# A second expert matrix split on TensorE, pick expansion over 64 partitions, and half of the low parts on VectorE

### What does this kernel compute?

```python
def _L0_ffn_ref(x, w_q, keys, expert_down, expert_up, norm_w):
    xn = _rmsnorm(x, norm_w)
    q = (xn @ w_q.T).reshape(b, t, H, 2, DK)
    sim1 = jnp.einsum('bthd,hkd->bthk', q[..., 0, :], keys[:, :, 0, :])
    sim2 = jnp.einsum('bthd,hkd->bthk', q[..., 1, :], keys[:, :, 1, :])
    s1, i1 = jax.lax.top_k(sim1, K)
    s2, i2 = jax.lax.top_k(sim2, K)
    ...
    fs, pk = jax.lax.top_k(all_sc, K)
    fi = jnp.take_along_axis(all_idx, pk, axis=-1)
    wd = expert_down[fi]
    wu = expert_up[fi]
    hidden = jax.nn.gelu(jnp.einsum('btd,bthkd->bthk', xn, wd), approximate=False)
    hidden = hidden * jax.nn.relu(fs)
    return jnp.einsum('bthk,bthkd->btd', hidden, wu)
x = x + _L0_xattn_ref(_layernorm(x, axis=-1), ctx_1024, ctx_1024, w_q, w_k, w_v, 1)
x = x + _L0_ffn_ref(_layernorm(x, axis=-1), ffn_w_q, ffn_keys, expert_down, expert_up, norm_w)
```

### Which lines change?

- The high and low parts of the second expert matrix are no longer made by ScalarE and VectorE from SBUF. TensorE copies a pair of blocks into a PSUM bank (an f32 matmul by an identity that carries the scale), ScalarE copies the high part out, TensorE subtracts it, ScalarE copies the low part out: two pairs in each slot of pass 1, from slot 5 on.
- The pick expansion takes a matmul over 64 partitions and 32 columns for each token tile, in place of one over 128 partitions and 64 columns; each tile has its own PSUM bank, and the weighted one-hots are half as large, without zeros.
- The first one-hots of a pass are built in slot 6, before in slot 7.
- The low part of odd pairs is subtracted and converted by VectorE in one instruction; TensorE's subtraction and ScalarE's copy remain for even pairs.
- The norm weights' column is made by transposes on TensorE, before by a load of its own; the second x is loaded later, and one memset is gone.

```diff
-    UP_AT = {3: (0, 1), 4: (2, 3), 6: (4, 5), 7: (6, 7)}
+    UP_FROM = 5
...
-    LOW_UP = {5: (0, 1, 2, 3), 8: (4, 5), 9: (6, 7)}
-    HOT_AT = (7, 8, 9, 10, 11, 12, 13, 14)
+    HOT_AT = (6, 8, 9, 10, 11, 12, 13, 14)
...
-        weights_t = sb("weights_t", [P, P, 2, NT, 2], F16)
+        weights_t = sb("weights_t", [P, P, 2, 2], F16)
...
-        hot_b = sb("hot_b", [P, 2, GT, 2, NT * NE], F16)
+        hot_b = sb("hot_b", [P, 2, GT, 2, NE], F16)
...
+        ident_up = w_hi[:, 1].rearrange("p e t -> p (e t)").bitcast(F32)[:, 0:P]
...
+        def pairs_at(k):
+            return [u for u in (2 * (k - UP_FROM), 2 * (k - UP_FROM) + 1) if 0 <= u < NPAIR]
+        def pair_bank(u):
+            return bank[u % 4][:].rearrange("p (e d) -> p e d", d=D)
...
-            load_x(1)
             weight(wv[:], halves(attn_wv), wv_loaded)
+            weight(norm_row, norm_w.partition_broadcast(P), norm_loaded)
             kv = ffn_keys.rearrange("(g h) k s c -> (h k) s g c", h=2)
             for s in range(2):
                 weight(keys_in[:, s], kv[:, s], keys_loaded)
             weight(ffn_wq_in, ffn_wq.rearrange("(g p) d -> p g d", p=P), keys_loaded)
-            sp.dma_start(norm_col, norm_w.rearrange("(a p) -> p a", p=P),
-                         allow_slow_non_contiguous=True).then_inc(keys_loaded, 16)
-            weight(norm_row, norm_w.partition_broadcast(P), norm_loaded)
+            load_x(1)
...
-            st.add(nc.gpsimd.memset(weights_t[:].rearrange("p c q t e -> p (c q t e)"), 0.0))
...
-                act.wait_ge(low_made, n + 1)
+                act.wait_ge(low_made, n // 2 + 1)
                 after(act, up_done, n + 1 - WBUF)
                 nc.scalar.activation(w_lo[:, n % WBUF].rearrange("p e t -> p (e t)"), h_ps[n % HBUF][:],
-                                     ACT.Copy).then_inc(w_lo_ready, 1)
+                                     ACT.Copy).then_inc(w_lo_even, 1)
...
-                    if lagged(stages, k, LOW_LAG):
+                    if lagged(stages, k, LOW_LAG) and n % 2 == 0:
...
-                            for half in range(2):
-                                at = g * GT + half * HG
+                            for t in range(NT):
                                 s = nc.scalar.activation(
-                                    tiles[:, :, :, at : at + HG],
-                                    s_ps[half][:].rearrange("p (n t j) -> p t j n", t=NT, n=HG), ACT.Copy,
+                                    tiles[:, t, :, g * GT : (g + 1) * GT],
+                                    s_ps[t][:].rearrange("p (n j) -> p j n", n=GT), ACT.Copy,
                                     scale=s_scale[:, 0:1])
                             s.then_inc(s_stored, 1)
...
-                    if it == 1 and k in UP_AT:
-                        for i in UP_AT[k]:
-                            tiles = slice(i * NE // NG, (i + 1) * NE // NG)
-                            act.wait_ge(scales_ready, 1)
-                            nc.scalar.activation(up[:, tiles, 0, :], up_in[:, tiles], ACT.Copy,
-                                                 scale=up_scale).then_inc(up_hi_ready, 1)
+                    if it == 1:
+                        for u in pairs_at(k):
+                            act.wait_ge(up_copied, u + 1)
+                            nc.scalar.activation(up[:, 2 * u : 2 * u + 2, 0, :], pair_bank(u),
+                                                 ACT.Copy).then_inc(up_hi_ready, 1)
+                        for u in pairs_at(k - 1):
+                            act.wait_ge(up_left, u + 1)
+                            nc.scalar.activation(up[:, 2 * u : 2 * u + 2, 1, :], pair_bank(u),
+                                                 ACT.Copy).then_inc(up_lo_ready, 1)
...
-            def low_up(i):
-                tiles = slice(i * NE // NG, (i + 1) * NE // NG)
-                dve.wait_ge(up_hi_ready, i + 1)
-                nc.vector.scalar_tensor_tensor(up[:, tiles, 1, :], up_in[:, tiles], up_scale, up[:, tiles, 0, :],
-                                               ALU.mult, ALU.subtract).then_inc(up_lo_ready, 1)
...
+                st.link(ts(ident_up, ident[:], up_scale, None, ALU.mult))
...
-                runs = [P, GT, 2 * NT, NE]
+                runs = [P, GT, 2, NE]
                 nc.vector.tensor_tensor(
-                    hot_b[:, g % 2].rearrange("p t q (z c) -> p t (q z) c", z=NT),
-                    hot_j[:].unsqueeze(2).to_broadcast(runs),
-                    weights_t[:, cols].rearrange("p t q z e -> p t (q z) e").unsqueeze(3).to_broadcast(
-                        [P, GT, 2 * NT, NE // 2, 2]), ALU.mult).then_inc(hot_ready, 1)
+                    hot_b[:, g % 2], hot_j[:].unsqueeze(2).to_broadcast(runs),
+                    weights_t[:, cols].unsqueeze(3).to_broadcast([P, GT, 2, NE // 2, 2]), ALU.mult).then_inc(hot_ready, 1)
...
+            def low_part(n):
+                dve.wait_ge(w_hi_ready, n + 1)
+                after(dve, up_done, n + 1 - WBUF)
+                nc.vector.tensor_tensor(w_lo[:, n % WBUF].rearrange("p e t -> p (e t)"), h_ps[n % HBUF][:],
+                                        w_hi[:, n % WBUF].rearrange("p e t -> p (e t)"),
+                                        ALU.subtract).then_inc(w_lo_odd, 1)
...
+                    if lagged(stages, k, LOW_LAG) and k % 2:
+                        low_part((it - 2) * NPAIR + k - LOW_LAG)
...
+            def split_up(k):
+                for u in pairs_at(k):
+                    if u == 0:
+                        pe.wait_ge(scales_ready, 1)
+                        pe.wait_ge(down_lo_ready, NE * ND // 4)
+                    after(pe, up_lo_ready, u - 3)
+                    mm(pair_bank(u), ident_up, up_in[:, 2 * u : 2 * u + 2, :], start=True, stop=False,
+                       skip_group_check=True).then_inc(up_copied, 1)
+                for u in pairs_at(k - 1):
+                    pe.wait_ge(up_hi_ready, u + 1)
+                    mm(pair_bank(u), minus16[:], up[:, 2 * u : 2 * u + 2, 0, :], start=False, stop=True,
+                       skip_group_check=True).then_inc(up_left, 1)
...
+            def low_part_done(n):
+                pe.wait_ge(w_lo_odd if n % 2 else w_lo_even, n // 2 + 1)
...
-                        after(pe, w_lo_ready, n - HBUF + 1)
+                        if n >= HBUF:
+                            low_part_done(n - HBUF)
...
-                    if lagged(stages, k, LOW_LAG):
+                    if lagged(stages, k, LOW_LAG) and n % 2 == 0:
                         pe.wait_ge(w_hi_ready, n - LOW_LAG + 1)
                         mm(h_ps[(n - LOW_LAG) % HBUF][:], minus16[:],
                            w_hi[:, (n - LOW_LAG) % WBUF].rearrange("p e t -> p (e t)"),
...
                             for i in range(GT):
-                                o = s_ps[i // HG][:, i % HG * NT * NE : (i % HG + 1) * NT * NE]
                                 for part in range(2):
-                                    m = mm(o, hot_a[:, g % 2, i, :], hot_b[:, g % 2, i, part, :],
-                                           start=(part == 0), stop=(part == 1))
+                                    for t in range(NT):
+                                        rows = slice(t * NPICK, (t + 1) * NPICK)
+                                        m = mm(s_ps[t][:, i * NE : (i + 1) * NE], hot_a[rows, g % 2, i, :],
+                                               hot_b[rows, g % 2, i, part, :], start=(part == 0), stop=(part == 1))
                             m.then_inc(s_filled, 1)
...
+                        if it == 1:
+                            split_up(k)
```

More of the change, by code:

```diff
@@ L53, in cross_attention_and_expert_ffn @@
     GT = 16
-    HG = GT // 2
     NG = P // GT
@@ L194, in cross_attention_and_expert_ffn @@
         norm_loaded = sem("norm_loaded")
+        norm_turned = sem("norm_turned")
         down_loaded = [sem(f"down_loaded{i}") for i in range(NCHUNK)]
@@ L220, in cross_attention_and_expert_ffn @@
         scales_ready = sem("scales_ready")
+        up_copied = sem("up_copied")
         up_hi_ready = sem("up_hi_ready")
+        up_left = sem("up_left")
         up_lo_ready = sem("up_lo_ready")
@@ L255, in cross_attention_and_expert_ffn @@
         low_made = sem("low_made")
-        w_lo_ready = sem("w_lo_ready")
+        w_lo_even = sem("w_lo_even")
+        w_lo_odd = sem("w_lo_odd")
         up_done = sem("up_done")
@@ L460, in body @@
                                 turned[:, 0 : 2 * P].unsqueeze(2).to_broadcast([P, 2 * P, 2]), ACT.Copy)
[L461 to L466, removed]
+                            w = nc.scalar.activation(
+                                weights_t[:],
+                                turned[:, 2 * P : 4 * P].rearrange("p (q t) -> p t q", q=2).unsqueeze(
+                                    3).to_broadcast([P, P, 2, 2]), ACT.Copy)
                             w.then_inc(picks_t_ready, 1)
@@ L504, in body @@
                                 act.wait_ge(keys_turned, 1)
```

(24 more changed lines are left out.)

### What does the profiler show before the change?

One profiled execution on the slowest core, in us unless ns is written; L12 is line 12 of the kernel. 1 busy time (PEld: TensorE's weight loads), 2 busy tenths in 40 slices (PEclk: granted clock), 3 DMA queues, 4 the chain that ended last, 5 costly groups with the idle time before them and its releaser, 6 DMA issues.

```text
span 1210.0 us, 30564 instructions
## 1 busy us (share of the span) xinstructions
PE 1109.4 (92%) x11848; PEld 921.5 (76%) x11848; DVE 1050.9 (87%) x3880; ACT 842.8 (70%) x1664; POOL 4.5 (0%) x20
## 2 busy tenths in 40 slices
PE   4363599999999999999999999999999999998998
PEld 3242378888888888888888888888888888887886
DVE  1899989899898989899898989899898989899822
ACT  2264377777777777777777777777777767776765
POOL 1000000000000000000000000000000000000000
PEclk9776799999999999999999999999999999999999
DMA  9200000000000000000000000000001000000000
GB/s 344 95 1 18 1 19 2 19 11 11 18 2 28 2 28 2 19 11 20 10 2 27 2 27 2 19 10 19 11 1 28 2 19 2 10 2 11 2 11 9
DMA packets 18704, 26.46 MB, mean 22 GB/s; under 512 B 1280, under 2 KB 17536, under 8 KB 17536
## 3 DMA queue, kind: packets, MB, share of 16 engines
q1 hardware_dynamic: 18560, 24.52, 6.1%
HBM read 20.32 MB, written 4.19 MB: 20 GB/s over the span
## 4 chain that ended last, share of the span: by engine, by line
PE 66%; DVE 20%; ACT 7%; issue 6%; POOL 0%; DVEq 0%; ACTq 0%; POOLq 0%
PE bank L1040 21%; PE bank L1022 12%; PE bank L1072 9%; PE bank L1024 6%; PE bank L1153 6%; PE bank L1046 3%; DVE hot_a L823 3%; DVE hot_b L832 2%; PE bank L1110 2%; PE bank L1117 2%; PE bank L1137 2%; DVE top_at L729 2%; ACT bank L434 2%; PE bank L1091 1%; ACT L499 1%
## 5 line engine op out<-in xcount | busy, mean ns | idle before, releaser
L1040 PE MATMUL bank<-z,down_t 128*128 128x256 f16 x3072 | 378.9, 273 | 8.5 <-ACT w_lo L424 8.5
L1022 PE MATMUL bank<-up,w_hi 128*128 128x256 f16 x2048 | 349.2, 273 | 1.8 <-DVEq L866 1.8
L1040 PEld LDWEIGHTS bank<-z,down_t 128*128 128x128 f16 x3072 | 292.5, 98 | 65.4 <-ACT w_lo L424 20.5
L434 ACT ACTIVATE bank<-bank,gelu_scale 128x256 f32<-128x256 f32 x512 | 208.1, 444 | 174.1 <-PE bank L1040 171.8
L1024 PE MATMUL bank<-up,w_lo 128*128 128x256 f16 x1024 | 279.1, 273 | 0.0
L846 DVE TENSOR_TENSOR bank<-bank,s_all 128x512 f32<-128x512 f32 x256 | 177.4, 693 | 86.9 <-ACT bank L434 81.4
L1022 PEld LDWEIGHTS bank<-up,w_hi 128*128 128x128 f16 x2048 | 199.7, 98 | 49.5 <-issue 2.1
L476 ACT ACTIVATE s_all<-bank,s_scale 128x512 f32<-128x512 f32 x256 | 162.1, 684 | 82.2 <-PE bank L1072 81.2
L417 ACT ACTIVATE w_hi<-bank 128x512 f16<-128x512 f32 x256 | 155.1, 606 | 31.5 <-DVE bank L846 31.0
L1072 PE MATMUL bank<-hot_b,hot_a 128*128 128x64 f16 x4096 | 143.5, 194 | 27.1 <-DVE hot_b L832 24.9
L1072 PEld LDWEIGHTS bank<-hot_b,hot_a 128*128 128x128 f16 x4096 | 138.2, 99 | 36.6 <-DVE hot_b L832 34.1
(11 more groups left out here) (124 smaller groups left out, 1005.8 us busy)
## 6 DMA issues: line engine op xcount, KB each, us to landing
x_in<-in_x SPq DMA_DIRECT2D x16, 256.0 KB, 2.8
q_t<-in_ctx SPq DMA_DIRECT2D x16, 256.0 KB, 2.9
s_all<-in_L_ffn_expert_down SPq DMA_DIRECT2D x4, 1024.0 KB, 12.1
s_all<-in_L_ffn_expert_up SPq DMA_DIRECT2D x4, 1024.0 KB, 19.9
out_dram<-x SPq DMA_DIRECT2D x16, 256.0 KB, 2.2
up<-in_L_ffn_w_q SPq DMA_DIRECT2D x1, 2048.0 KB, 11.1
up<-in_L_ffn_keys SPq DMA_DIRECT2D x2, 256.0 KB, 6.1
up<-in_L_xattn_w_q SPq DMA_DIRECT2D x1, 256.0 KB, 3.0
```

Of the source, the lines that this page charges most:

```text
L434: g = nc.scalar.activation(tile, tile, ACT.Gelu, scale=gelu_scale[:, 2 * k + e : 2 * k + e + 1])
L1022: mm(acc[t], w_hi[:, (n - UP_LAG) % WBUF, e, cols], up[:, 2 * j + e, part, :], start=(j == 0 and e == 0 and t == 0 and part == 0), stop=Fa ...
L1040: h = mm(h_ps[n % HBUF][:, e * NTOK : (e + 1) * NTOK], down_t[:, gp, a, j * P : (j + 1) * P], z16[:, (it + 1) % 3, zp, a, :], start=(e == ...
```

### What were the times without the change?

| | |
|---|---|
| time, median of 3 runs | 1213.31 us (1211.32 to 1216.95) |
| the profiled execution's time | 1211.85 us |
| its span | 1210.0 us |
| PE (TensorE matmuls) busy | 1109.4 us, 92% |
| DVE (VectorE) busy | 1050.9 us, 87% |
| ACT (ScalarE) busy | 842.8 us, 70% |
| chain that ended last | PE 66%, DVE 20%, ACT 7%, issue 6% |

### What did the forecast say?

TensorE was taken to bound the kernel from pass 2 on, in pass 1 VectorE where TensorE waits. 1213 - 28 - 9 + 13 = 1189 us, with slightly shorter matmuls 1186 us; range 1160 to 1262 us.

### What happened to the run time?

Faster: a run takes 2.8% less time than it did.

The kernel took 1182.04 us (median of 4 runs, 1177.41 to 1182.40) against 1215.13 us (median of 4, 1211.32 to 1217.32): a ratio of 0.972, 95% interval 0.969 to 0.975, some 33 us less.

What follows compares the result with a forecast made beforehand.

Steps and rivals of the forecast that it cites:

- TensorE bounds the kernel from pass 2 on: From pass 2 on: TensorE busy nine tenths or more, matmuls following each other; VectorE close behind, ScalarE with room.
- the subtractions: Low parts on TensorE: half of 256 subtractions go, 0.22 us each, 128 x 0.22 = 28 us less.
- VectorE's balance: VectorE: 128 low-part instructions of 0.69 us add 88 us, halved weighted one-hots of 1.225 us save 78 us: even.
- pass 1 at 9 us less: Pass 1: VectorE's low parts of the second matrix go, one-hots move a slot earlier; 9 us less.
- the two token tiles of the pick expansion side by side: Pick expansion: 64 matmuls a group stay near 1.1 us; entering and leaving the form costs 0.1 us, 13 us over 128 groups.
- The way to the other side: Pick expansion: tiles don't overlap, 27 ns a matmul, 1.73 us a group, 82 us more, kernel 1258 us; chance of slower 0.27.
- shorter matmuls: Pick expansion: matmuls of 32 columns a little shorter than 64, taking the sum of 1189 to the forecast 1186 us.

### Why was the prediction right?

The main cause of the outcome is that 128 of TensorE's 256 subtractions of the high part are gone, on the engine that sets the time: with all low parts back on TensorE and ScalarE a pass took 67.92 us against 65.83 us with half of them on VectorE, and the kernel 1203.49 us against 1182.04 us, 21 us by the medians and 26.5 us by the traces counted from the same point, the attention's first softmax maximum. The preparation of the expert matrices brought 9.5 us. The kernel gained 34.3 us counted in this way, so what is left of the change, the narrow pick expansion and the earlier one-hots, took back 1.7 us by this sum.

- I had said that TensorE bounds the kernel from pass 2 on, and that the subtractions, 0.22 us each, are worth 28 us. That held: 1.76 us of the 2.09 us per pass are they, and the rest is a shorter wait for ScalarE's low parts, between 380 and 880 us 2.1 us in all against 4.3 us. That 28 and 26.5 us lie so close is in part luck: the twelve full passes gave 12 x 2.09 = 25.1 us, more than forecast for them, and the rest of the kernel only 1.4 us.
- I had called VectorE's balance even, 88 us more for low parts against 78 us less for halved one-hots. The low parts took 87.4 us, but a one-hot of half the size took 692 and not 612 ns, so only 156.8 - 88.6 = 68.2 us came back. Two rows of the kernel before, stretch 600 to 740 us, would have told it, for another f16 tensor operation at both sizes:

```profile
L779 DVE TENSOR_TENSOR hot_a<-hot_a,top_at 128x2048 f16<-128x2048 f16 x2 | 2.5, 1225 | 0.3
...
L785 DVE TENSOR_TENSOR hot_a<-hot_a 128x1024 f16<-128x1024 f16 x2 | 1.4, 691 | 0.1
```

- It cost little, since TensorE is idle for only 0.4 us of a pass after the change. But the margin was smaller than I knew, and the forecast named no way in which VectorE sets the pass. With the one-hots at their old size and the low parts on VectorE the kernel took 1237.96 us, above the kernel before: VectorE's work per pass grew from 63.0 to 67.1 us, and the pass with it, from 65.83 to 69.88 us. VectorE was idle for 2.8 us of a pass in both kernels, so its 96% busy was as full as it got here. So the narrow expansion paid on VectorE, and not on TensorE; without it the best part of the change would have been a loss.
- I had put pass 1 at 9 us less, by VectorE's low parts of the second matrix that stood before the first one-hots, without a sum behind the 9. Counted from the first softmax maximum, the first expert product came 9.5 us earlier. With the old split alone put back 5.5 us of these were lost and TensorE waited 8.5 us for the first one-hots again; the other 4.0 us were not taken apart. So the cause named is shown for 5.5 us, and that the sizes agree so well is partly luck.
- I had the two token tiles of the pick expansion side by side at the price of before, plus 0.1 us for each group of 16 tokens, for going into the form with 64 partitions, 13 us in all. They do overlap: the 64 matmuls of a group take 0.90 us, and 1.61 us when the order keeps neighbours on the same tile, with 1268.29 us for the kernel. I had overrated a group before: 1.09 us was its busy time with the last matmul's tail, and by the distance of starts it took 0.93 us. Going into the form costs 0.10 us more than the usual 0.11 us between starts. In sum the expansion costs TensorE 128 x 0.06 = 8 us.
- The way to the other side that I had named, tiles that don't overlap, at 1.73 us a group and 1258 us, was well priced: the order that keeps neighbours on the same tile gives just this case, 1.61 us and 1268.29 us.
- The first one-hots a slot earlier were worth something I had not counted outside pass 1: before, the first group of each pass started 0.39 to 0.46 us after the start of the matmul ahead of it, its weight loads waiting 0.40 us for one-hots, and the others 0.11 us; with the change all start after 0.20 us. That takes about 0.3 us from each pass, some 5 us in 16. No run put the slot back alone.

In sum, 28 + 9 - 13 and some 3 for shorter matmuls gave 27 us against 33 us measured by the medians. The traces, counted from the same point, give 26.5 us for the low parts and 9.5 us for the preparation, less 1.7 us for the rest, 34.3 us. So the difference lies in the expansion, forecast to cost 10 us net: the form cost 8 us, and some 5 us came back in the first group of each pass.

The Trainium skill, TensorEngine Tiling (Array Packing), section Tiling Modes, says that tiles on different partitions load and multiply in parallel and that a change of mode drains the engine. The 14 ns against 25 ns a matmul agree with the first, and the 0.10 us more at each entry would fit the second, though no trace here shows a drain as such. The Trainium skill, TensorE: Matmul & The Clock Gate, section Back-to-back issue gap, gives about 25 ns as the floor for 1 to 64 columns. The 25 ns that 64 matmuls of 32 columns took each with neighbours on the same tile agree; with neighbours on different tiles they took 14 ns each, below that floor, and 32 matmuls of 64 columns over 128 partitions took 0.93 us, 29 ns each.

### What carries over to other kernels?

Moving work from the engine that sets the time to one that is busy nine tenths paid here only because that one was relieved in the same change: price both sides from rows of the right size, since half the elements cost more than half the time, and don't take the last few per cent of an engine's idle time for room. Matmuls over half the partitions overlapped only when neighbours in the program were on different halves, each with its own PSUM bank, so alternate them, and count a fixed price for each entry into that form. Compare traces from a milestone behind the start, and by the distance between passes, not by totals or ends.

### What did the runs show of the hardware that was not expected?

- TensorE's clock in pass 1 came with the work it was given. Between 120 and 150 us the granted clock was 0.78 before, with TensorE busy 16.90 of 30 us, and 1.00 after, busy 28.42 us; three groups of the pick expansion in pass 1 took 1.89 us before, against 1.10 us in later passes. With the old split alone put back the granted clock there was 0.67 and TensorE busy 18.44 us. So the f32 copies that the new split adds to TensorE go with a higher clock, and the work around them went faster.
- Waits in the full passes can cost clock too. In the kernel with the one-hots at their old size, TensorE waited 1.61 us for a low part at 356.95 us, and its next 12 matmuls took 2.72 us, against 1.47 us for the same 12 behind a like wait at 426.86 us; the granted clock between 357 and 362 us was 0.71.
- The same eight f32 matmuls near 23 us took 1.99 us in the executions profiled of three kernels (the one before, the one with the low parts undone, the one with the old split) and 3.78 us in those of the three others, the changed kernel among them, though the granted clock between 20 and 24 us reads 1.00 in all six. The ratio is near that of the two levels, 1.2 and 2.4 GHz, but that it was the clock is an inference. The eight f32 matmuls ahead of them, at 16 us, took 3.63 to 3.78 us in all six. The attention's first softmax maximum came at 26.2 to 27.0 us in the three fast cases and at 29.0 to 31.3 us in the others. What decides it from one execution to the next was not found; a difference of 5 us between medians of this kernel should not be explained without it.
